# Attention values on TensorE: whole or in two halves within a step, in steps that open a head group and in steps ahead of a projection

### Which function is being tuned?

```python
B, S, D, H, G = 8, 1024, 256, 16, 4        # head size 16, 4 key/value heads
def attn(x, Wq, Wk, Wv, Wo):
    q = rope(x @ Wq); k = rope(x @ Wk); v = x @ Wv
    scores = einsum('bhqd,bhkd->bhqk', q, k) / sqrt(D)
    p = softmax(scores, axis=-1)
    return einsum('bhqk,bhkd->bqhd', p, v).reshape(B, S, D) @ Wo
x = x + layernorm(attn(layernorm(x), Wq, Wk, Wv, Wo))
x = x + layernorm(einsum('bsd,od->bso', layernorm(x), ternary(weight) * alpha) + bias)
```

### What does the change do?

`values_at` says behind which pair (1 the first, 3 the last) which halves of the values stand. Steps that open a head group in `pv`, and steps whose next step has a job behind its first pair, now also have them whole behind the last pair. This holds only where row maxima are still being made (`s < self.maxima`). Each float32 half of a tile shows in the trace as two matmuls for each of four heads (x8, 128x256), and the whole as x8 of 128x512.

```diff
     def values_at(self, s):
 
         kinds = [job[0] for job in self.jobs_behind(s, 1)]
+        if s < self.maxima and (s % KT == LAG or s + 1 < STEPS and self.jobs_behind(s + 1, 1)):
+            return {3: ALL}
         if kinds and kinds[0] not in ("XT", "VN"):
             return {3: ALL}
         return {1: (0, 1), 3: (1, 2)}
```

### Where does the old version spend its time?

The page is one execution under the profiler, slowest core; times in us unless marked ns, Lnnn a source line. Parts: engine busy times, 40 slices in busy tenths (PEclk is TensorE's granted clock), DMA queues, the critical chain, the costliest instruction groups (busy, mean ns, idle before and its releaser), DMA issues.

```text
span 1390.4 us, 32411 instructions
## 1 busy us (share of the span) xinstructions
PE 1354.2 (97%) x12632; PEld 400.1 (29%) x12632; DVE 1292.6 (93%) x1303; ACT 1219.3 (88%) x2430; POOL 778.9 (56%) x1048
## 2 busy tenths in 40 slices
PE   8899999999999999999999999999999999999997
PEld 6122222222222222222222222222222222222224
DVE  6899999999999999999999999999999999999845
ACT  3489999899999999999998999999999999999893
POOL 5633564757556575656637575465756546364243
PEclk9599999999999999999999999999999999999998
DMA  4222131612343131531316123441323313131111
GB/s 151 77 50 75 39 86 42 135 44 72 68 105 87 33 97 41 131 75 42 84 37 153 41 64 79 88 101 29 105 40 82 94 34 89 33 92 29 48 33 46
DMA packets 133324, 99.06 MB, mean 71 GB/s; under 512 B 78549, under 2 KB 119381, under 8 KB 131733
## 3 DMA queue, kind: packets, MB, share of 16 engines
q1 hardware_dynamic: 133028, 96.87, 28.1%
q10 hardware_dynamic: 144, 0.13, 0.0%
HBM read 46.01 MB, written 24.63 MB: 51 GB/s over the span
## 4 chain that ended last, share of the span: by engine, by line
PE 79%; DVE 7%; ACT 7%; POOL 2%; DMA 2%; issue 2%; SPq 1%; DVEq 0%; ACTq 0%; POOLq 0%
PE pv L1300 33%; PE smax L1278 31%; ACT probs L1113 5%; DVE row_max L1719 5%; PE ring L1537 3%; PE ring L1331 3%; PE ring L1501 3%; PE ring L1544 2%; ACT heads L1188 1%; PE ring L1483 1%; PE ring L1515 1%; DMA inv_rows<-inv_sums_dram 1%; ACT rot_in L1086 1%; DVE probs L1716 1%; DMA alpha_sb<-in_L_ffn_alpha 1%
## 5 line engine op out<-in xcount | busy, mean ns | idle before, releaser
L1719 DVE TENSOR_REDUCE row_max<-smax 128x1 f32<-128x1024 f32 x1008 | 1169.3, 1215 | 46.1 <-PE smax L1278 40.8
L1113 ACT ACTIVATE probs<-ring 128x512 f32<-128x512 f32 x2048 | 1100.7, 598 | 94.6 <-PE ring L1331 70.9
L1331 PE MATMUL ring<-q_rows,k_rows 50*128 50x512 f16 x2048 | 639.0, 384 | 1.9 <-DMA q_rows<-max_rows 1.8
L1300 PE MATMUL pv<-probs,v_cols 128*32 128x256 f32 (+1 forms) x7096 | 625.7, 424 | 6.1 <-ACT heads L1188 6.1
L1278 PE MATMUL smax<-k_rows,q_rows 48*128 48x512 f16 x2016 | 614.7, 385 | 7.6 <-DVE row_max L1719 4.1
L1278 PEld LDWEIGHTS smax<-k_rows,q_rows 48*128 48x128 f16 x2016 | 112.7, 94 | 458.7 <-DVE row_max L1719 245.1
L1300 PEld LDWEIGHTS pv<-probs,v_cols 128*32 128x32 f32 x7096 | 139.8, 108 | 345.7 <-issue 190.2
L1331 PEld LDWEIGHTS ring<-q_rows,k_rows 50*128 50x128 f16 x2048 | 131.7, 93 | 54.0 <-ACT probs L1113 47.6
L655 POOL TENSOR_TENSOR attnT<-pairs,inv_rows 128x512 f32<-128x512 f32 x31 | 39.5, 1275 | 186.8 <-DMA inv_rows<-inv_sums_dram 186.8
L994 POOL TENSOR_SCALAR row_unit<-row_max 128x16 f32<-128x16 f32 x64 | 16.7, 261 | 148.4 <-ACT max_parts L1132 148.0
L333 POOL TENSOR_SCALAR sf_nm<-sf_bn 128x4 f32<-128x4 f32 x15 | 3.4, 226 | 88.0 <-DVE sf_bn L1708 88.0
(11 more groups left out here) (226 smaller groups left out, 1040.7 us busy)
## 6 DMA issues: line engine op xcount, KB each, us to landing
q_stage_dram<-q_parts SPq DMA_DIRECT2D x48, 256.0 KB, 2.5
q_rows<-q_stage_dram SPq DMA_DIRECT2D x30, 384.0 KB, 5.6
res<-in_L_attn_x SPq DMA_DIRECT2D x16, 512.0 KB, 4.2
pairs<-heads SPq DMA_DIRECT2D x63, 128.0 KB
inv_rows<-inv_sums_dram SPq DMA_DIRECT2D x31, 256.0 KB
out<-res SPq DMA_DIRECT2D x15, 512.0 KB, 3.8
x_in<-in_L_attn_x SPq DMA_DIRECT2D x7, 1024.0 KB, 6.8
k_rows<-k_stage_dram SPq DMA_DIRECT2D x62, 96.0 KB, 2.9
```

Of the source, the lines that this page charges most:

```text
L1113: eng.activation(probs[:, s % PSLOTS, j, :], ring[:, (h.base + n) % RING, :], ACT.Exp, scale=score_unit).then_inc(ring_read, 1)
L1300: mm = eng.matmul(pv[j * VCOLS:(j + 1) * VCOLS, cols], v_cols[:, g, kt, :], probs[:, s % PSLOTS, j, cols], start=(kt == 0 and first == 0), ...
L1331: eng.matmul(ring[:, (h.base + n) % RING, :], k_rows[at:to, g, kt * P:(kt + 1) * P], q_rows[at:to, h.qc, g * KVP + j // 2, :], start=True, ...
L1719: eng.tensor_reduce(row_max[:, g % 2, at:at + 1], smax[:, side, :, :].rearrange("p c n -> p (c n)"), AX.X, ALU.max).then_inc(max_read, 1)
```

### What were the times without the change?

| | |
|---|---|
| median of 3 runs | 1387.01 us |
| profiled execution | 1392.4 us, span 1390.4 us |
| PE busy | 1354.2 us (97%) |
| DVE busy | 1292.6 us (93%) |
| ACT busy | 1219.3 us (88%) |
| POOL busy | 778.9 us (56%) |
| granted TensorE clock, mean | 0.985 of full speed |
| chain that ended last, by engine | PE 79%, DVE 7%, ACT 7% |

### What was predicted before the run?

The prediction took TensorE and VectorE to bound the steps together. Steps ahead of a job cost 16.5 us, a quarter caught up, openings even: 1387 + 12 = 1399 us, 8 times in 10 between 1377 and 1413.

### What happened to the run time?

New time over old: 1.0138, so slower.

The changed kernel takes 1409.2 us (median of 4 runs, 1408.81 to 1409.72) against 1387.01 us: 22.2 us more by the medians, a ratio of 1.0138 with a 95% interval of 1.0116 to 1.0161. It is slower by more than 1%.

The account below looks back on a forecast made before the run.

Parts of the forecast that it names:

- The main cause: In changed steps the fourth score tile waits for the first one's bank, ring of three, until about 1.10 us.
- The count of steps: The change turns 112 of 512 steps: 87 directly ahead of a job, 25 that only open a head group.
- The cost of a turned step: A changed step ahead of a job takes 2.40 us instead of 2.21; 87 times 0.19 is 16.5 us.
- VectorE as a second bound: VectorE bounds the steps together with TensorE: reductions of 2.3 us a step, idle only 27.4 us in 1000.
- The give-back: Plain steps catch up a quarter of 16.5 us, as VectorE's 2.3 us leave TensorE 0.1 there.
- The opening steps: Opening a head group: second pair fills the values' 0.35 us wait, last tile waits for late ScalarE; called even.
- The way to the other side: ScalarE's lead hides the ring wait: turned steps save 0.14 us, openings 0.35; about 1370 us; faster by over 1% 0.16.

### Why was the prediction right in its direction and its main cause, and too low in its size?

The prediction said 1399 us, 12 us more; it was 1409.2 us, 22.2 us more.

**The main cause** of the loss: with the values whole behind the last pair, nothing stands between the two pairs of a step. A step makes four score tiles in a ring of three PSUM banks, so the fourth needs the bank of the first, which ScalarE has not read out by then. In such a step of the changed kernel (a turned step) TensorE sends three score tiles and all four matmuls of the row maxima, then idles until the first exponential ends: the fourth tile starts 1.15 us into the step, the values 0.32 us later, and the whole takes 0.99 us, so 2.46 us against 2.21 us in halves. With VectorE's reductions cut from 1216 to 425 ns such steps stayed at 2.464 us. With the exponentials cut alone, from 599 to 382 ns, they took 2.25 to 2.65 us, as VectorE was then often the last. With both cut they took 2.251 us, 213 ns less for exponentials that are 217 ns shorter. Before the change the fourth tile's bank came free just as late, 1.14 us into the step, and the half of the values that stood between the pairs covered that wait with useful work.

**The count of steps**, 112, of which 87 ahead of a job (a projection or output job in the next step), was right: 896 value matmuls fell away, eight a step.

**The cost of a turned step** ahead of a job was the mis-sized term. The prediction took 0.19 us; the two traces show 0.247 us on average (2.250 to 2.497, over 79 of the 87). The step that failed is the duration of an exponential. The prediction divided a run of eight exponentials, 4.34 us, by eight and got 0.54 us. That is the pace of a queue in which one exponential starts before the one ahead has ended. The wait here is a chain, first tile, exponential, fourth tile, and a chain takes the full duration of one instruction: 0.50 us from the step's start to the exponential's, 0.60 us for it, 0.05 us to the fourth tile, 1.146 us, where the prediction had about 1.10. The stretch from there to the values was 0.32 us and not 0.30. So the pairs end at 1.46 us and not at 1.40, and the step takes 2.46 us and not 2.40. Two smaller things partly cancel: a late VectorE adds 0.033 us to the average, and the same steps before the change took 2.250 us on average and not 2.21.

The Trainium skill, page "ScalarE: Activation LUTs", section "What ACT_TABLE_LOAD costs", gives an ACTIVATE with immediate scale and bias as 186 ns plus 0.833 ns a column and an overlap of about 93 ns back to back. Applied to the exponentials here, whose scale comes from a register, that is an estimate of 613 ns for 512 columns and 399 ns for 256. The traces have 599 and 382 ns, and starts 493 ns apart in a queue, an overlap of about 0.11 us.

**VectorE as a second bound** was wrong. The prediction read VectorE's short idle time, 27.4 us in 1000, as a sign that both engines bound the steps together. With VectorE's reductions cut to a third the kernel before still took 2.213 us for a plain step (in halves, without a job), and the 416 steps from the second to the 14th of the 16 half-batches (32 steps each) became 2.2 us shorter in all. The whole kernel took 1377.49 us with this cut, against 1392.4 us; the other 12.7 us lie outside these steps, in part at another granted clock, and how much of them is VectorE's stays open. In the 416 steps VectorE followed TensorE closely and held it up almost nowhere. It adds a little to the change's cost, since 14 of 79 turned steps meet a late VectorE and take over 2.60 us: with the reductions cut the mean fell from 2.497 to 2.464 us.

**The give-back** failed for the same reason. The prediction let plain steps catch up a quarter of 16.5 us, by a slack of 0.1 us a step that VectorE's pace was to leave TensorE. TensorE had no such slack. In those 416 steps, 19.5 us were lost ahead of jobs; 2.3 us came back, in the job steps right behind, and 0.5 us in all others.

**The opening steps**, the first that add to `pv` for a new head group, were called even and cost a little: 0.13 us each, 2.4 us for 19 of them. The order of events was as told, a tile that waits for a ScalarE made late by the heads' copy, and the fourth tile starts 1.28 us into the step. With the values whole in the opening steps alone the time moved by a ratio of 1.0008 (0.9991 to 1.0025), which is no difference that can be told; with the values whole only ahead of jobs it was 1.0124 (1.0089 to 1.0159).

**The way to the other side**, that ScalarE's lead hides the ring wait and each turned step saves 0.14 us, did not come about: none of the 79 steps saved it, and none took less than 2.45 us. The fourth tile needs a bank that TensorE filled in the same step, so a lead of ScalarE does not bring it forward. Even with exponentials of 382 ns the step took 2.25 us, more than the 2.21 us of halves.

### What carries over to other kernels?

Work that stands between two uses of a small ring is not free to move just because its engine is the busiest: ask what the engine would wait for in its place, and take the chain of one buffer, write, read, write again, at full instruction durations and not at the pace of a queue. Two engines above 90% busy need not both bound; the one that follows the other shows short idle times too, and a run with its work cut tells. When one wait is taken away, look for the next one behind it before booking the gain: in the 60 turned steps in which the fourth tile set the length, the second pair started up to 0.91 us into the step, and where VectorE held it until 1.09 us the step was longer. So with the exponentials cut alone VectorE became the next wall, and these steps gained far less than 0.21 us on average (2.497 to 2.448 us).

### What did the runs show of the hardware?

The chain that ended last went over in large part to VectorE with the change, although VectorE holds little up. The page of the changed kernel has:

```profile
PE 49%; DVE 39%; ACT 5%; issue 3%; POOL 2%; DMA 1%; SPq 1%; DVEq 0%; ACTq 0%; POOLq 0%
```

Before it was PE 79% and DVE 7%. With VectorE's reductions cut to 425 ns the changed kernel went from 1408.92 to 1398.22 us, 0.8%, and not by anything near 39%: where two engines run close together, the chain can follow either.

The steps repeat to a few nanoseconds: of the 79 turned steps ahead of a job that were compared, 60 take 2.464 us within 0.006, and 53 had taken 2.213 us within 0.006 in the kernel before. At this grain a change of 1% is read step by step from one trace of each kernel, where whole executions of one kernel scatter by several microseconds (1389.51 to 1398.82 us for the kernel before on one chip).
